# Third pair's first products ahead of the first pair's half-tiles; last tile in other banks, its quadrant split by parts

### Which function is being tuned?

```python
att = softmax(gelu(gelu(cond @ W0 + b0) @ W1 + b1) @ W2 + b2)     # [64, 8]
agg_w = einsum('bk,koi->boi', att, weight)                        # [64, 64, 64]
agg_b = att @ bias_k
h = einsum('boi,bih->boh', agg_w, x) + agg_b[:, :, None]          # mixes the 64 rows of a batch
y = einsum('bsd,od->bso', h, ffn_weight) + ffn_bias
# adapter chosen per batch from lora_start_indices; some batches have none
out = x + y + lora_B[adapter] @ (lora_A[adapter] @ h)
```

### Which lines change?

At the third pair, TensorE does P1 and P2 ahead of the four half-tiles of pair 0; the half-tiles of pair 1 then come one after each of P6, P7, P5 and P3. SyncE moves the first `x` rows behind the stores of the weight sums, and issues both refills of pair 1 ahead of the first store of results. ScalarE and VectorE take these steps in an order of their own for this pair. In the last pair, the last tile's half-tiles go to `group_x`, and quadrant 21 of the result is split into high and low part in two parts.

```diff
@@ SyncE
-            sp.wait_ge(wn_summed, WN + 1)
-            for i in range(2):
-                load_x(i, i)
             sp.wait_ge(ws_hi_ready, 1)
             sp.wait_ge(ws_lo_ready, 1)
             for g, part in enumerate((ws_hi, ws_hi, ws_lo)):
                 sp.dma_start(ws_dram[g, :, :].rearrange("c (b o) -> (c b) o", o=P), part[:].bitcast(F32)).then_inc(ws_out, 16)
+            for i in range(2):
+                load_x(i, i)
...
-            def second_tile(q):
-                reload_x(q, 1)
-                refill(q, 1)
-
-            first_tile(1)
+            reload_blk(1)
+            for i in range(2):
+                refill(1, i)
+            store(0, 0)
+            reload_x(1, 0)
 
             def body(q):
                 store(q - 2, 1)
...
                     load_raw(q + 1)
-                second_tile(q - 1)
+                reload_x(q - 1, 1)
+                if not is_pair(q, PLAIN_PAIRS):
+                    refill(q - 1, 1)
@@ ScalarE
             left_high_first("S2", 1, 1)
+            z12_high(1)
             z11_high(1)
-            z12_high(1)
+            copy_p1(PLAIN_PAIRS)
             blk_high(1, 0)
+            for i in (1, 0):
+                t_high(1, i)
...
-                    z21_high(q)
+                    act.wait_ge(half_done, half_by(q - 1, 1, 1))
+                    for n in range(NPART):
+                        z21_high_last(n)
@@ VectorE
+            def z21_low_last(n):
+                dve.wait_ge(last_hi_ready, n + 1)
+                dve.tensor_tensor(quad(z_lo, "21")[:, n, :], u[:, 2, n, :], quad(z_hi, "21")[:, n, :].bitcast(F32),
+                                  ALU.subtract).then_inc(last_lo_ready, 1)
...
+                if is_pair(q, PLAIN_PAIRS):
+                    z_low(1, "21", u[:, 2, :, :])
+                    left_low(q, "A22")
+                    z_low(1, "22", c22_raw[:])
+                    blk_low(1, 1)
+                    left_low(q, "S1")
+                    left_low(q, "S4")
+                    make_u2(q)
+                    add_x(1, 0, 0)
+                    left_sum(q + 1, "S1")
+                    left_sum(q + 1, "S3")
+                    make_u3(q)
+                    add_x(1, 0, 1)
+                    z_low(q, "11", u[:, 1, :, :])
+                    blk_low(q, 0)
+                    left_low(q + 1, "S3")
+                    make_u4(q)
+                    make_c22(q)
+                    p_22(q)
+                    add_x(1, 1, 0)
+                    left_low(q + 1, "A11")
+                    left_sum(q + 1, "S2")
+                    make_c12(q)
+                    p_12(q)
+                    add_x(1, 1, 1)
+                    make_c21(q, 0)
+                    left_low(q + 1, "A12")
+                    make_c21(q, 1)
...
+                    return
...
                     make_c21(q, 0)
+                    z21_low_last(0)
                     make_c21(q, 1)
-                    z_low(q, "21", u[:, 2, :, :])
-                    for i in range(2):
-                        for h in range(NH):
-                            add_x(q, i, h)
+                    z21_low_last(1)
+                    for h in range(NH):
+                        add_x(q, 0, h)
+                    for h in range(NH):
+                        add_x(q, 1, h, group_x[:, h, :])
@@ TensorE
             def mix_z(q, i, h):
+                very_last = is_pair(q, LAST) and i == 1
...
+                if very_last:
+
+                    result = group_x[:, h, :]
+                    pe.wait_ge(c12_made, q)
+                else:
+                    result = out_ps[h][:]
+                    if not (is_pair(q, 0) and i == 0):
+                        pe.wait_ge(half_added, half_by(q, i, h) - 2)
...
-            for i in range(2):
-                for h in range(NH):
-                    mix_z(0, i, h)
 
             def body(q):
                 products(q, "P1")
+                if is_pair(q, PLAIN_PAIRS):
+
+                    products(q, "P2")
+                    for i in range(2):
+                        for h in range(NH):
+                            mix_z(0, i, h)
+                    for i in (1, 0):
+                        mix_p(1, i)
+                    products(q, "P6")
+                    mix_z(1, 0, 0)
+                    products(q, "P7")
+                    mix_z(1, 0, 1)
+                    products(q, "P5")
+                    mix_z(1, 1, 0)
+                    products(q, "P3")
+                    mix_z(1, 1, 1)
+                    products(q, "P4")
+                    return
```

More of the change, by code:

```diff
@@ L320, in adaln_ffn @@
         z_lo_ready = {name: sem(f"z_lo_{name}") for name in QUADS}
+        last_hi_ready = sem("last_hi_ready")
+        last_lo_ready = sem("last_lo_ready")
         p_owned = sem("p_owned")
@@ L650, in z12_high @@
                 act.wait_ge(c12_made, q)
+                act.wait_ge(half_done, half_by(q - 1, 0, 1))
                 z_high("12", u[:, 0, :, :])
@@ L661, in z21_high, with z21_high_last @@
                 z_high("21", u[:, 2, :, :])
+            def z21_high_last(n):
+                act.wait_ge(c21_made, LAST * NPART + (n + 1 - NPART))
+                act.activation(quad(z_hi, "21")[:, n, :], u[:, 2, n, :], ACT.Copy).then_inc(last_hi_ready, 1)
             def blk_high(q, i):
@@ L786, in body @@
                 z21_high(q - 1)
-                left_high(q, "A22", None if is_pair(q, PLAIN_PAIRS) else (q - 1, "P4"))
                 if is_pair(q, PLAIN_PAIRS):
                     act.wait_ge(mix_summed, OG // 2)
+                    left_high(q, "A22", None)
+                else:
+                    left_high(q, "A22", (q - 1, "P4"))
                 z22_high(q - 1)
                 blk_high(q - 1, 1)
-                copy_p1(q)
-                for i in (1, 0):
-                    t_high(q - 1, i)
+                if not is_pair(q, PLAIN_PAIRS):
+                    copy_p1(q)
+                    for i in (1, 0):
+                        t_high(q - 1, i)
                 left_high(q, "S1", (q, "P1"))
@@ L929, in t_low, with add_x @@
                                          in1=tile_ps[i][0:MISC, 0:P], op0=ALU.mult, op1=ALU.add).then_inc(t_lo_ready, 1)
-            def add_x(q, i, h):
+            def z21_low_last(n):
+                dve.wait_ge(last_hi_ready, n + 1)
+                dve.tensor_tensor(quad(z_lo, "21")[:, n, :], u[:, 2, n, :], quad(z_hi, "21")[:, n, :].bitcast(F32),
+                                  ALU.subtract).then_inc(last_lo_ready, 1)
+            def add_x(q, i, h, result=None):
                 dve.wait_ge(x_in[i], (q + 1) * 16)
                 dve.wait_ge(half_done, half_by(q, i, h))
-                dve.tensor_tensor(xo[:, i, HALVES[h]], out_ps[h][:], xo[:, i, HALVES[h]], ALU.add).then_inc(half_added, 1)
+                dve.tensor_tensor(xo[:, i, HALVES[h]], out_ps[h][:] if result is None else result, xo[:, i, HALVES[h]],
+                                  ALU.add).then_inc(half_added, 1)
             def make_masks():
@@ L1058, in _ @@
             left_sum(PLAIN_PAIRS, "S4")
+            left_low(PLAIN_PAIRS, "S2")
             for h in range(NH):
                 add_x(0, 0, h)
+            z_low(1, "12", u[:, 0, :, :])
             z_low(1, "11", u[:, 1, :, :])
-            left_low(PLAIN_PAIRS, "S2")
-            z_low(1, "12", u[:, 0, :, :])
-            blk_low(1, 0)
+            make_c11(PLAIN_PAIRS)
             for h in range(NH):
                 add_x(0, 1, h)
+            blk_low(1, 0)
+            for i in (1, 0):
+                t_low(1, i)
             def body(q):
                 more = not is_pair(q, LAST)
+                if is_pair(q, PLAIN_PAIRS):
[26 more added lines that the diff above has]
+                    make_c21(q, 1)
+                    z_low(q, "12", u[:, 0, :, :])
+                    left_low(q + 1, "S2")
+                    left_sum(q + 1, "S4")
+                    return
                 z_low(q - 1, "21", u[:, 2, :, :])
@@ L1212, in mix_z @@
             def mix_z(q, i, h):
+                very_last = is_pair(q, LAST) and i == 1
                 if h == 0:
                     pe.wait_ge(blk_lo_ready, blk_by(q, i))
-                    pe.wait_ge(z_lo_ready["11" if i == 0 else "21"], q + 1)
+                    if very_last:
+                        pe.wait_ge(last_lo_ready, NPART)
+                    else:
+                        pe.wait_ge(z_lo_ready["11" if i == 0 else "21"], q + 1)
                 else:
                     pe.wait_ge(z_lo_ready["12" if i == 0 else "22"], q + 1)
-                if not (is_pair(q, 0) and i == 0):
-                    pe.wait_ge(half_added, half_by(q, i, h) - 2)
+                if very_last:
+                    result = group_x[:, h, :]
+                    pe.wait_ge(c12_made, q)
+                else:
+                    result = out_ps[h][:]
+                    if not (is_pair(q, 0) and i == 0):
+                        pe.wait_ge(half_added, half_by(q, i, h) - 2)
```

(4 more changed lines are left out.)

### What did one profiled run look like?

The page is one execution under the profiler, slowest core; times in us unless marked ns, Lnnn a source line. Parts: engine busy times, 40 slices in busy tenths (PEclk is TensorE's granted clock), DMA queues, the critical chain, the costliest instruction groups (busy, mean ns, idle before and its releaser), DMA issues.

```text
span 433.0 us, 9683 instructions
## 1 busy us (share of the span) xinstructions
PE 420.6 (97%) x3131; PEld 405.1 (94%) x3131; DVE 319.8 (74%) x604; ACT 159.7 (37%) x302; POOL 2.5 (1%) x12
## 2 busy tenths in 40 slices
PE   5999998999999999999999999999999999999996
PEld 4999996989999999999999999999999999999994
DVE  2897975578696886869687786868678686958665
ACT  4697944214141322424142332514233241413311
POOL 2000000000000000000000000000000000000000
PEclk8899998999999999999999999999999999999999
DMA  7998762855447474463738454463736446374455
GB/s 236 344 332 227 235 175 59 261 158 176 140 167 183 136 227 148 156 170 109 200 114 236 139 188 138 123 202 113 224 136 203 136 139 193 126 190 136 142 165 206
DMA packets 37535, 76.74 MB, mean 177 GB/s; under 512 B 15096, under 2 KB 17308, under 8 KB 37520
## 3 DMA queue, kind: packets, MB, share of 16 engines
q1 hardware_dynamic: 37520, 76.55, 57.7%
HBM read 57.76 MB, written 18.77 MB: 177 GB/s over the span
## 4 chain that ended last, share of the span: by engine, by line
PE 83%; DMA 9%; DVE 3%; ACT 2%; SPq 2%; issue 1%; DVEq 0%; ACTq 0%
PE group_a L1193 37%; PE group_x L1193 27%; PE out_ps L1221 9%; PE out_ps L1228 3%; DMA wn_sb<-in_w_rows 2%; PE group_a L1166 2%; DMA out<-xo 2%; DMA raw<-in_x_t 2%; PE group_x L1166 1%; DMA w_raw<-in_wa 1%; DMA ws_scratch<-ws_lo 1%; DMA b_sel<-ws_scratch 1%; PE t_ps L1210 1%; PE spare_ps L1210 1%; DVE xo L934 1%
## 5 line engine op out<-in xcount | busy, mean ns | idle before, releaser
L1193 PE MATMUL group_a<-wa_hi,xs 128*128 128x268 f32 x896 | 175.8, 287 | 0.0
L1193 PEld LDWEIGHTS group_a<-wa_hi,xs 128*128 128x128 f32 x896 | 143.4, 188 | 1.9
L1193 PE MATMUL group_x<-wa_hi,xs 128*128 128x268 f32 x672 | 132.5, 287 | 0.0
L1193 PE MATMUL group_a<-wa_lo,xs 128*128 128x268 f32 x448 | 128.2, 286 | 0.0
L1193 PEld LDWEIGHTS group_x<-wa_hi,xs 128*128 128x128 f32 x672 | 107.5, 188 | 0.7
L1193 PE MATMUL group_x<-wa_lo,xs 128*128 128x268 f32 x336 | 96.2, 286 | 0.0
L628 ACT ACTIVATE xs<-raw 128x512 fp32r<-128x512 f32 x84 | 52.5, 625 | 96.4 <-PE group_x L1193 58.7
L1193 PEld LDWEIGHTS group_a<-wa_lo,xs 128*128 128x128 f32 x448 | 84.5, 189 | 1.8
L1193 PEld LDWEIGHTS group_x<-wa_lo,xs 128*128 128x128 f32 x336 | 63.3, 188 | 0.7
L636 ACT ACTIVATE z_hi<-u 128x536 fp32r<-128x536 f32 x45 | 29.3, 654 | 93.2 <-PE out_ps L1228 82.3
L864 DVE TENSOR_TENSOR xs<-raw,xs 128x512 fp32r<-128x512 f32 x84 | 57.5, 684 | 1.4 <-ACT xs L628 1.4
(11 more groups left out here) (129 smaller groups left out, 453.0 us busy)
## 6 DMA issues: line engine op xcount, KB each, us to landing
xo<-in_x SPq DMA_DIRECT2D x32, 512.0 KB, 3.7
out<-xo SPq DMA_DIRECT2D x30, 512.0 KB, 2.7
b_sel<-up_scratch SPq DMA_DIRECT2D x64, 192.0 KB
raw<-in_x_t SPq DMA_DIRECT2D x36, 256.0 KB, 4.5
raw<-in_x_t SPq DMA_DIRECT2D x14, 512.0 KB, 5.4
w_raw<-in_wa SPq DMA_DIRECT2D x8, 536.0 KB, 7.7
wn_sb<-in_w_rows SPq DMA_DIRECT2D x8, 512.0 KB, 5.8
mix_scratch<-mix SPq DMA_DIRECT2D x1, 1024.0 KB, 7.2
```

The lines of the kernel that those rows point to most:

```text
L1193: mm = pe.matmul(group[:, part, 0:PART], xs[:, place, x_part, own], w_part[:, c, cols], start=(c == 0 and k == 0), stop=(c == HK - 1 and k ...
```

### What were the times without the change?

| what | before |
|---|---|
| median of 3 runs | 435.41 us (434.39 to 437.03) |
| profiled execution, its own time | 434.7 us |
| its span in the trace | 433.0 us |
| mean granted TensorE clock | 0.988 |
| busy share: TensorE, VectorE, ScalarE | 97%, 74%, 37% |
| granted clock 66.0 to 69.0, 69.0 to 72.5, 72.5 to 76.0 us | 1.00, 0.52, 0.99 |
| one product (24 matmuls) on TensorE, from the chain of waits | 2.96 us |
| first half-tile of pair 0 begins / P1 of the third pair begins | 66.03 us / 73.64 us |
| P1 of the fourth pair begins | 100.03 us |
| last half-tile on TensorE begins / last add on VectorE begins | 428.57 us / 429.77 us |

### What happened to the run time?

Slower: a run takes 0.71% more time than it did.

| what | before | after |
|---|---|---|
| median of 20 runs each | 435.1 us (433.52 to 437.03) | 438.43 us (436.25 to 439.5) |
| profiled execution, its own time | 434.7 us | 436.99 us |
| its span in the trace | 433.0 us | 435.3 us |
| first work on TensorE behind the plain pairs, to the first `mix_p` of the fourth pair | 66.03 to 102.84 us | 66.36 to 105.09 us |

The changed kernel is slower by 0.7%: ratio 1.0071, 95% interval 1.0059 to 1.0083. The profiled execution is one of its quicker ones.

A forecast was written before the change was run, and what follows sets the result against it. TensorE was taken to bound the kernel, hardly stopping inside the loop of pairs. The sum was 435.4 - 5.2 + 6.2 - 0.8 = 435.6, taken as 435.0 us, no change, within 431.0 to 437.6.

The forecast's parts named there:

- both `b_sel` waits go, worth 5.2 us: TensorE, third pair's start: waits of 2.11 and 1.03 us for `b_sel` vanish; with lost clock, 5.2 us gained.
- a new wait of 4.6 us ahead of P3 and 1.6 of lost clock: Third pair: raw lands near 90.6, u3 ready near 92.5, TensorE wants it at 88; gives back 6.2 us.
- the end gains 0.8 us: Last tile: its 0.79 us wait for bank and adder goes, through other banks and a split by parts.
- part of the lost clock may hide behind VectorE's backlog: Third pair: some of the 1.6 us lost clock may not cost time, so 435.0 was taken instead of 435.6.
- the strongest way to slower: Raw wait leaves VectorE behind; fourth pair's P1 waits 2 to 3 us more for `make_c21`: 438.3; slower had chance 0.18.

### Why was the prediction wrong?

The kernel was forecast unchanged, 435.0 us with 431.0 to 437.6 as the range; it took 438.43. The new wait that decided it was forecast; what failed was the sum around it: one transfer left out, a gain at the end that hardly came, and lost time taken to be hidden.

**The main cause.** TensorE's third pair got a wait for VectorE in exchange for two waits for `b_sel`. Both refills of `b_sel` were put ahead of the first store on SyncE, and the half-tiles that the first refill waits for came later, so the load of the fourth pair's raw rows began 5.2 us later (83.84 instead of 78.64) and landed at 91.46 instead of 85.58. Of the 5.2 us the second refill makes 3.3 and the later half-tiles 1.9. VectorE, whose new order has the sums of these rows ahead of `make_u3`, stood still for them, and TensorE waited 4.49 us for P3 and ran it at a granted clock near 0.58, 1.5 us longer. Three runs show it from three sides. With the second refill alone put back behind the store and the raw load, raw landed at 86.99, the wait ahead of P3 was gone, and the time was 435.38 us against 434.67 of the kernel before (a `b_sel` wait of 2.55 us was back). With these sums, and the splits and adds behind them, moved behind `make_c22`, raw landed just as late, P3 did not wait, and the time was 434.4 against 434.67. With the sums moved and the first tile's x rows fetched ahead of the second refill, TensorE was busy for 30.97 of 31 us there, and the kernel took 431.37 against 434.08, ratio 0.9932 (0.9908 to 0.9955), where the change itself has 1.0071. The same products ahead of the half-tiles thus come out 0.7% slower or 0.7% faster, by what stands in front of what in two in-order queues (the change of the end is in both).

The Trainium skill's page "TensorE: Matmul & The Clock Gate" (section "Architectural detail: the array is 16× 32×32, not 1× 128×128") says that VectorE's queue is strictly first in, first out. The trace agrees: P7's last matmul began at 83.42 and u2 was done at 83.06, yet `make_u3` began at 92.80, behind 4.08 and 3.62 us of waiting for transfers that it does not read.

**Right: both `b_sel` waits go, worth 5.2 us.** They went; the size holds a slip, as the terms named, 2.11, 1.03 and 1.6, add up to 4.7, and the sum should have been 436.1 instead of 435.6. In the kernel with both transfers off VectorE's path the stretch from TensorE's first work behind the plain pairs to the fourth pair's `mix_p` took 31.90 us instead of 36.81: 4.9 less. In the trace of the kernel before with only its end changed these waits were 1.11 and 3.33 us and the stretch took 38.38, so the size differs from execution to execution.

**Right: a new wait of 4.6 us ahead of P3 and 1.6 of lost clock.** Measured 4.49 and 1.5. The chain was as told: raw at 90.6 by the forecast, 91.46 in the trace. That the size agrees so well is in part luck: u3 was done at 93.51, not 92.5, and TensorE came to P3 at 89.16, not 88, and the two misses of about 1 us cancel.

**Wrong: the other transfer behind the refills was left out of the sum.** VectorE's add of the second pair's first half-tile needs the first tile's x rows, and their reload waits for the same store. It was issued 5.2 us later too (82.96 instead of 77.77), and TensorE's next half-tile waits for the add. In the trace of the changed kernel that is only 0.37 us, but in the run with the last tile's x rows loaded early, whose third pair is the same, the rows landed later and it was 2.12, with 3.03 for P3 behind it. The time lost in the stretch was 1.9 us, where the forecast's sum had one, and 2.6 in that other trace. Against a third pair without waits (31.90 us) the changed kernel lost 6.8 us there, where the forecast had 6.2: 4.49 for P3, 1.5 for its slow matmuls, about half a us around the wait for the add and a quarter ahead of the fourth pair's P1. The median lies 1.44 us above the profiled execution, which these landing times may account for; no slow execution of this very kernel was traced, so that part stays open.

**Wrong: the end gains 0.8 us.** TensorE did begin the last tile 0.73 us earlier. But the last tile's x rows, which are reloaded behind the store of the tile before in the same buffer, landed 1.15 us after VectorE was ready for them, and the last add began about 0.1 us earlier against the first of these half-tiles than before (4.95 against 5.03 us). With these rows loaded early into another buffer the last add came 0.7 us sooner behind the last matmul. On the kernel before, the change of the end alone made no difference that can be measured (434.83 against 434.67). Before the change VectorE's add, at 428.84, waited for TensorE and not for these rows, and nothing in the rows that the forecast used showed when they landed. The trace had their load, though, issued at 425.38; with the 3.4 us from issue to add of the changed kernel (427.96 to 431.34), an estimate puts them at 428.8, with nothing to spare.

**Wrong: part of the lost clock may hide behind VectorE's backlog.** The sum came to 435.6 and was rounded down to 435.0 on this ground. P4 followed P3 and its half-tile without a wait, and P1 of the fourth pair followed P4 within 0.3 us, so nothing was hidden: 1.5 us of slow P3 stayed in the time. Between the two traces it adds up: 434.7 before, 0.3 by which TensorE came later to the stretch, 1.9 in it, 0.1 less at the end, make 436.8; the profiled execution took 436.99. The medians lie 3.3 us apart, the two profiled executions 2.3; the 1.0 us between is in neither trace.

The range was too narrow upward, and the strongest way to slower, VectorE so late that the fourth pair's P1 waits 2 to 3 us, did not happen (the gap there was a quarter of a us); beyond the forecast wait for u3, the traces show the x rows, the unhidden clock and the missing gain at the end.

### What carries over to other kernels?

When work is moved ahead on an issuing queue, list every transfer that now stands behind it and who consumes each; not only the one with the longest wait. On an in-order engine, put the step that another engine waits for in front of the steps that wait for a transfer: the same late load cost a wait of 4.5 us or none, by whether the sums that need it stood ahead of `make_u3` or behind. And a wait taken from the last matmuls is worth only what the next wait, here a buffer's reload, lets through; look at when that one lands before counting the gain.

### What did the runs show of the hardware?

The landing of one and the same 512 KB load varied by 1.8 us: the first tile's x rows were ready for VectorE 4.2 and 4.1 us after the issue in two traces (82.96 to 87.15; 82.86 to 86.96), 5.2 in a third (83.41 to 88.65) and 5.9 in a fourth (83.19 to 89.08), with the same issues around it. One trace of a kernel with such a wait on its path can be a quick one, as the changed kernel's was.

After the waits of 2.11, 2.55, 3.33 and 4.49 us that interrupted TensorE in these traces, the granted clock read 0.52 to 0.58 in the stretch behind the wait; behind waits of 1.51, 1.11 and 1.03 it read 1.00. Behind the wait of 2.12 us it read 0.75, over the four matmuls that ran before the next wait. The Trainium skill's page "TensorE: Matmul & The Clock Gate" (section "What's actually happening") has two levels, 1.2 and 2.4 GHz; the trace agrees, since the matmuls of P3 began 0.23 us apart at first and 0.12 later.
